# A fused recommendation tower: the last block's dense part moves from TensorE to ScalarE, one affine step from ScalarE to VectorE

## What was changed

1. `dense_of_last` is gone from TensorE. ScalarE, after its part of the last slot, copies block 3's part of `h1d` into PSUM banks 4 and 5 (two copies of 128x256), and the first layer of block 3 adds onto them. Both halves of each bank pair now start at column 0.
2. The third tile of block 2's affine step goes to VectorE, behind its last slot, and that tile is turned into a bank of its own (bank 1).
3. The `keep_clock(3)` ahead of block 2's `turn_out` becomes `keep_clock(1)`.

```diff
--- before.py
+++ after.py
@@ -193,7 +193,7 @@
         turn_bank = [[fp, fp]] * LAST + [[ps[:, 0, :], ps[:, 1, :]]]
         five_bank = [tp[:, 2 * P:3 * P]] * LAST + [ps[:, 3, 0:P]]
         o_last = [ps[:, 2, 0:MAXD // 2], tp[:, 0:MAXD // 2]]
-        on_bank = [[fp] * 3] * LAST + [[ps[:, 3, :], fp, ps[:, 0, :]]]
+        on_bank = [[fp] * 3] * (LAST - 1) + [[fp, fp, ps[:, 1, :]], [ps[:, 3, :], fp, ps[:, 0, :]]]
         l1_bank = [[fp] * 4] * LAST + [[ps[:, 4, :], ps[:, 4, :], ps[:, 5, :], ps[:, 5, :]]]
         l2_bank = [[fp] * 2] * (LAST - 1) + [[ps[:, 1, :]] * 2, [ps[:, 2, :], ps[:, 1, :]]]
         l3_bank = [tp[:, 3 * P:]] * (LAST - 1) + [ps[:, 1, 0:P], ps[:, 3, 0:P]]
@@ -219,8 +219,8 @@
             sem(n) for n in ("x_in", "g_done", "g_copied", "zclear", "za_ok", "zb_ok", "fa_t", "fb_t", "f_ok", "five_t", "five_ok")]
         o_done, o_bn, o_mv, o_sd, o_r, on_ok, z_t, z_c = [
             sem(n) for n in ("o_done", "o_bn", "o_mv", "o_sd", "o_r", "on_ok", "z_t", "z_c")]
-        hd_done, hd_ok, m1_done, hs_ok, h1_ok, m2_done, h2_ok, m3_done, y_ok, out_ok = [
-            sem(n) for n in ("hd_done", "hd_ok", "m1_done", "hs_ok", "h1_ok", "m2_done", "h2_ok", "m3_done", "y_ok",
+        hd_done, hd_ok, l1_ok, m1_done, hs_ok, h1_ok, m2_done, h2_ok, m3_done, y_ok, out_ok = [
+            sem(n) for n in ("hd_done", "hd_ok", "l1_ok", "m1_done", "hs_ok", "h1_ok", "m2_done", "h2_ok", "m3_done", "y_ok",
                              "out_ok")]
 
 
@@ -485,6 +485,11 @@
                     nc.vector.tensor_scalar(on[:, i * BLK:(i + 1) * BLK], o_last[h][:, at:at + BLK], omv[:, 0:1], ors[:, 0:1],
                                             ALU.subtract, ALU.mult).then_inc(on_ok, 1)
 
+            def affine_by_dve(k):
+
+                nc.vector.tensor_scalar(zn[:, 2, :], on_bank[k][2][:, 2 * BLK:3 * BLK], gl_c[:, 2:3], bl_c[:, 2:3],
+                                        ALU.mult, ALU.add).then_inc(zn_dve, 1)
+
             def add_dense(k):
                 dve.wait_ge(m1_done, k + 1)
                 if k == 0:
@@ -547,6 +552,8 @@
                     low_weights(n - WLM_SLOT)
                 if 0 <= n - 1 < N:
                     scale_rows(n - 1)
+            dve.wait_ge(z_t, LAST)
+            affine_by_dve(LAST - 1)
             turn_first(LAST, 0)
             turn_first(LAST, 1)
             turn_second(LAST)
@@ -556,10 +563,9 @@
             moments_of_last()
             scale_last()
             dve.wait_ge(z_t, LAST + 3)
-            nc.vector.tensor_scalar(zn[:, 2, :], on_bank[LAST][2][:, 2 * BLK:3 * BLK], gl_c[:, 2:3], bl_c[:, 2:3],
-                                    ALU.mult, ALU.add).then_inc(zn_dve, 1)
+            affine_by_dve(LAST)
             dve.wait_ge(m1_done, LAST + 2)
-            nc.vector.tensor_scalar(h1[:, 2:4, :], l1_bank[LAST][2][:, 2 * BLK:4 * BLK].rearrange("p (i b) -> p i b", i=2),
+            nc.vector.tensor_scalar(h1[:, 2:4, :], l1_bank[LAST][2][:, 0:2 * BLK].rearrange("p (i b) -> p i b", i=2),
                                     0.0, None, ALU.max).then_inc(h1_dve, 1)
             dve.wait_ge(m2_done, LAST + 2)
             nc.vector.tensor_scalar(h2[:, 1, :], l2_bank[LAST][1][:, BLK:2 * BLK], b2_c[:, 1:2], 0.0,
@@ -749,8 +755,8 @@
                     if n == HD[2 * i + 1]:
                         copy_hidden(i)
                 if n == N + 3:
-                    for i in range(3):
-                        affine(LAST - 1, i)
+                    affine(LAST - 1, 0)
+                    affine(LAST - 1, 1)
                 if n == N + 2:
                     std_of_out(LAST - 1)
                 k = block_at(n, 7, LAST - 1)
@@ -767,6 +773,11 @@
                         copy_five(block_at(n, FIVE_AT))
                     if block_at(n, THIRD_AT, LAST - 1) is not None:
                         copy_y(block_at(n, THIRD_AT, LAST - 1))
+
+            act.wait_ge(t_ok, N)
+            for i in (0, 2):
+                nc.scalar.activation(l1_bank[LAST][i][:, 0:2 * BLK].rearrange("p (i b) -> p i b", i=2),
+                                     h1d[:, i:i + 2, LAST * BLK:], ACT.Copy).then_inc(l1_ok, 1)
             copy_features(LAST, 0)
             copy_features(LAST, 1)
             copy_five(LAST)
@@ -971,23 +982,21 @@
                     last.then_inc(z_t, 1)
 
             def first_layer(k, i):
-                pe.wait_ge(z_c, 3 * k + 3)
+                pe.wait_ge(z_c, 3 * k + (3 if k < LAST - 1 else 2))
+                if k == LAST - 1:
+                    pe.wait_ge(zn_dve, 1)
                 for kk in range(3):
                     last = nc.tensor.matmul(fp[:, i * BLK:(i + 1) * BLK], w1_sb[:, kk, i * P:(i + 1) * P],
                                             zn[:, kk, :], start=(kk == 0), stop=(kk == 2))
                 return last
 
-            def dense_of_last():
-
-                for i in (0, 2):
-                    nc.tensor.matmul(l1_bank[LAST][i][:, i * BLK:(i + 2) * BLK], ident, h1d[:, i:i + 2, LAST * BLK:],
-                                     start=True, stop=False, skip_group_check=True)
-
             def first_layer_of_last():
+                pe.wait_ge(l1_ok, 2)
                 for kk in range(3):
-                    pe.wait_ge(*((z_c, 3 * LAST + 1 + kk) if kk < 2 else (zn_dve, 1)))
+                    pe.wait_ge(*((z_c, 3 * LAST + kk) if kk < 2 else (zn_dve, 2)))
                     for i in range(4):
-                        last = nc.tensor.matmul(l1_bank[LAST][i][:, i * BLK:(i + 1) * BLK], w1_sb[:, kk, i * P:(i + 1) * P],
+                        at = i % 2 * BLK
+                        last = nc.tensor.matmul(l1_bank[LAST][i][:, at:at + BLK], w1_sb[:, kk, i * P:(i + 1) * P],
                                                 zn[:, kk, :], start=False, stop=(kk == 2), skip_group_check=True)
                         if kk == 2 and i % 2:
                             last.then_inc(m1_done, 1)
@@ -1083,7 +1092,7 @@
                 if 0 <= n - 2 < N:
                     mix_rows(n - 2)
                 if n == N + 3:
-                    keep_clock(3)
+                    keep_clock(1)
                     turn_out(LAST - 1)
                 k = block_at(n, 8, LAST - 1)
                 if k is not None:
@@ -1153,7 +1162,6 @@
             out_of_last()
             second_layer(LAST - 1, 0)
             second_layer(LAST - 1, 1).then_inc(m2_done, 1)
-            dense_of_last()
             turn_out(LAST)
             third_layer(LAST - 1)
             first_layer_of_last()
```

## The computation

```python
e = stack([tbl_f[ids[:, f]] for f in range(26)], axis=1)      # 512 x 26 x 64
x = layer_norm(dense_t @ Wd.T, gd, bd)                        # 512 x 128
y = layer_norm(einsum('bnd,ed->bne', e, Ws), gs, bs)
y = layer_norm(einsum('bne,pn->bep', y, Wsi), gsi, bsi)       # 512 x 128 x 32
T = concatenate([x[:, None, :], swapaxes(y, 1, 2)], axis=1)   # 512 x 33 x 128
Z = einsum('bnd,bmd->bnm', T, T)
out = layer_norm(Z[:, TRIL_I, TRIL_J] @ Wl.T, gl, bl)         # 512 x 512
z = out * (arange(512) < 384)
h = concatenate([z, dense_t], axis=1)                         # 512 x 768
h = maximum(h @ W_top1 + b_top1, 0.0)                         # 512 x 512
h = maximum(h @ W_top2 + b_top2, 0.0)                         # 512 x 256
return h @ W_top3                                             # 512 x 1
```

## Baseline

| | |
|---|---|
| median of 3 runs | 170.07 us (169.26 to 170.26) |
| the profiled execution's own time | 170.21 us |
| its span in the trace | 168.4 us |
| mean granted TensorE clock | 0.99 of full speed |

### One profiled run, no edit

How to read it: one execution, slowest core, us unless ns; L and a number is a source line. 1 busy time by engine, 2 the same in 40 slices (tenths; PEclk the granted TensorE clock), 3 DMA queues, 4 the chain that set the end, 5 groups by cost and what they waited for, 6 DMA issues and landing times.

```text
span 168.4 us, 5280 instructions
## 1 busy us (share of the span) xinstructions
PE 153.8 (91%) x2163; PEld 119.5 (71%) x2163; DVE 114.7 (68%) x317; ACT 99.5 (59%) x291; POOL 99.5 (59%) x108
## 2 busy tenths in 40 slices
PE   7489987999997888898999999989979999989994
PEld 6185645776676767685789787668968877779983
DVE  2537964788979598738959687398685966974510
ACT  3202349788878566836886587468655866633231
POOL 3777777777777777777777777777777500000000
PEclk9999999999999879999999999999999999999999
DMA  4831641139211111111111111111111100000000
GB/s 133 282 94 23 213 155 23 33 43 312 45 28 27 23 35 27 29 26 27 31 28 31 32 27 23 34 24 27 31 27 24 34 4 0 6 2 4 0 0 0
DMA packets 6380, 8.29 MB, mean 49 GB/s; under 512 B 3154, under 2 KB 4051, under 8 KB 6228
## 3 DMA queue, kind: packets, MB, share of 16 engines
q0 software_dynamic: 3328, 3.41, 10.3%
q1 hardware_dynamic: 2740, 4.37, 8.0%
q10 hardware_dynamic: 288, 0.17, 0.5%
HBM read 7.95 MB, written 0.00 MB: 47 GB/s over the span
## 4 chain that ended last, share of the span: by engine, by line
POOL 53%; PE 24%; issue 17%; DMA 3%; ACT 1%; POOLq 1%; DVE 0%
POOL emb L283 53%; PE ps L859 2%; PE ps L845 2%; PE ps L1008 2%; DMA emb<-in_tables,idx 2%; PE ps L916 2%; PE ps L976 2%; PE ps L990 2%; PE ps L938 2%; PE ps L885 2%; PE ps L827 1%; PE ps L791 1%; PE ps L1000 1%; DMA ids_sb<-in_ids 1%; PE ps L1017 1%
## 5 line engine op out<-in xcount | busy, mean ns | idle before, releaser
L283 POOL DMA_INDIRECT emb<-in_tables,idx x104 | 99.3, 955 | 33.9 <-issue 31.1
L640 ACT ACTIVATE vsq<-ps 128x512 f32<-128x512 f32 x32 | 19.2, 599 | 15.0 <-PE ps L859 14.2
L845 PE MATMUL ps<-mix,es 128*64 128x64 f32 (+5 forms) x320 | 25.9, 284 | 0.0
L414 DVE TENSOR_REDUCE ss<-vsq 128x16 f32<-128x512 f32 x32 | 21.6, 676 | 4.9 <-ACT vsq L640 4.8
L845 PEld LDWEIGHTS ps<-mix,es 128*64 128x64 f32 x320 | 20.4, 138 | 5.4 <-issue 0.8
L859 PE MATMUL ps<-u,wg 64*128 64x128 f32 x256 | 22.9, 297 | 0.1
L827 PE MATMUL ps<-gram,et 128*128 128x128 f32 (+1 forms) x112 | 20.7, 303 | 2.0 <-ACT et L624 1.5
L390 DVE TENSOR_TENSOR qe<-ps,emb 128x256 f32<-128x256 f32 (+2 forms) x32 | 11.9, 371 | 15.3 <-PE ps L827 15.1
L424 DVE TENSOR_TENSOR T<-ps,r 128x512 f32<-128x512 f32 x32 | 21.8, 681 | 0.1
L859 PEld LDWEIGHTS ps<-u,wg 64*128 64x128 f32 x256 | 16.8, 186 | 4.0 <-issue 0.9
L885 PEld LDWEIGHTS ps<-T 128*32 128x32 f32 x1024 | 12.1, 111 | 10.5 <-issue 10.1
(11 more groups left out here) (137 smaller groups left out, 221.7 us busy)
## 6 DMA issues: line engine op xcount, KB each, us to landing
emb<-in_tables,idx POOLq DMA_INDIRECT x104, 2.5
wl_sb<-in_wlt SPq DMA_DIRECT2D x1, 1280.0 KB, 6.0
w_sb<-in_w SPq DMA_DIRECT2D x2, 512.0 KB
w_sb<-in_w SPq DMA_DIRECT2D x1, 768.0 KB
dn<-in_dense_t SPq DMA_DIRECT2D x1, 512.0 KB, 3.9
wsi_sb<-in_wsi_rows SPq DMA_DIRECT2D x1, 208.0 KB, 3.6
hot_sb<-in_hot SPq DMA_DIRECT2D x1, 160.0 KB
wd_sb<-in_wdt SPq DMA_DIRECT2D x1, 128.0 KB, 5.6
```

What stands on the lines that cost most here:

```text
L283: nc.gpsimd.indirect_dma_start(emb[:, c % NBUF, t, :], None, tables, bass.IndirectOffsetOnAxis(ap=idx[:, at:at + 1], axis=0),).then_inc(ga ...
L414: nc.vector.tensor_reduce(ss[:, m % 2, :], vsq[:, m % 2, :].rearrange("p (s q) -> p s q", s=WIN), AX.X, ALU.add).then_inc(ss_ok, 1)
L640: nc.scalar.activation(vsq[:, m % 2, :].rearrange("p (h c) -> p h c", h=2), vp[m % 2], ACT.Square).then_inc(sq_ok, 1)
L845: last = nc.tensor.matmul(up[D * h:D * h + D, PROJ * s0:PROJ * (s0 + ns)], es[:, c % 2, t, :], mix[:, t, at:at + ns, :].rearrange("p b q - ...
```

## Timing with the edit

About level: a run takes 0.43% less time than it did.

| | before | after |
|---|---|---|
| median of 22 runs each | 169.81 us (169.17 to 171.42) | 169.30 us (168.46 to 169.65) |
| the profiled execution's own time | 170.21 us | 169.18 us |
| its span in the trace | 168.4 us | 167.4 us |

The ratio after/before is 0.9957, with a 95% interval of 0.994 to 0.9973: the kernel is a little faster, by 0.46 to 1.02 us. That ratio is not the quotient of the two medians, which is 0.9970; the medians differ by 0.51 us, inside the interval. Forecast were 169.45 us and no more than 1% of difference.

The account below looks back on a forecast made before the run. TensorE was taken to bound the tail, apart from short waits at joints between engines. Gains of 0.28 + 0.34 = 0.62 us at two joints, taken from 170.07, gave 169.45 us, range 168.8 to 170.2 us.

Parts of the forecast that it names:

- Block 2's affine step: First joint: third tile on VectorE lets TensorE's first layer start up to 0.39 us earlier; 0.28 us counted as gain.
- The unread products: Ahead of block 2's turn, which waits for VectorE anyway: removal widens the 0.20 us gap by half a microsecond, saves nothing.
- Block 3's turn: Second joint: without identity products ScalarE's affine step begins about 159.70 instead of 160.04 us; 0.34 us gained, the chain follows.
- The two copies: On ScalarE, about 0.4 us each, falling where it waits for TensorE for over 2 us.
- The clock: Wider gap halves the granted clock, doubling 4.44 us of matmuls at 148 to 153 us: about 174 us; slower, chance 0.03.

## Review

### Why the prediction was right, and where it missed

Lengths of the tail are taken in the traces from one instruction just ahead of the changed code to the start of the last copy of y. The main cause of the outcome: two joints in the tail, where TensorE stood between one engine and the next, became shorter, and their gains add up. With block 3's dense part (two products with the identity) put back on TensorE alone, the tail was 20.92 us long; with block 2's third affine tile (a third of the scaling and shifting after its layer norm) put back on ScalarE alone, it was 20.95; in the changed kernel, 20.66; in the kernel before, 21.21. 0.26 + 0.29 = 0.55 us, all of the difference, and the medians of 22 runs moved from 169.81 to 169.30 us, 0.51 us. The medians of the kernels with one part put back lie between, 169.45 and 169.59 us, where the kernel before had 169.72 us over 35 runs; their differences alone are too small to tell the parts apart. That is a 300th of the time; everything ahead of the tail, 145 of 168 us, is untouched.

- **Block 2's affine step.** Forecast was that the first layer starts up to 0.39 us earlier, and that 0.28 us reach the end, because VectorE's transposes are close behind. The first layer started 0.36 us earlier and 0.29 us were passed on; the 0.07 us between went to the transposes, which the next turn now waits for (they end at 150.77 us and it starts at 150.82). The mechanism was right, but the prediction did not work out how much earlier the transposes would be, so that 0.28 came within 0.01 us is in part luck. It is 0.36 and not 0.39 because ScalarE's instructions overlap: three tiles of 0.46 us take 1.16 us and two 0.81, so one tile is worth 0.35 us. The Trainium skill (ScalarE: Activation LUTs, What ACT_TABLE_LOAD costs) says that back-to-back ACTIVATEs overlap by some 93 ns; the trace is close to it, with (3 x 0.461 - 1.16) / 2 = 0.11 us here and 0.08 us between two copies.
- **The unread products.** Forecast was that taking out two of the products whose results nobody reads saves nothing, since the turn behind them waits for VectorE. With them put back the tail was 20.66 us, the same to a hundredth, and the median 169.28 us against 169.30. The ratio of that run, 0.9983 (0.9962 to 1.0004), is too coarse to show it.
- **Block 3's turn.** This step missed in its size. The prediction said that ScalarE, busy with block 2's second layer until 159.69 us, sets the start of the affine step, which begins 0.34 us earlier, "and the rest of the chain follows it". The first half held but for its size: the affine step does start as soon as ScalarE takes it, but 0.45 us earlier, since ScalarE starts an instruction before the last has ended. Its two second-layer instructions take 0.37 us each and 0.62 together, and the affine step started at 158.83 us though they ended at 158.93. The second half failed: the chain did not follow ScalarE's affine step, but TensorE's own order, which is turn, block 2's third layer (0.53 us in the chain of waits), block 3's first layer. Counted from VectorE's scaling of the tiles, the turn started 0.54 us earlier, about the half microsecond forecast; but its third product waits for the third scaled tile, so its last load ended only 0.23 us earlier, and the third layer started 0.27 us earlier. The first layer started 0.53 us after it, as before. So the term was 0.27 us and not 0.34. With the third layer moved behind block 3's second layer, the first layer started 0.26 us earlier still and then waited for ScalarE. The chain of waits of the kernel before showed it: the third layer from 160.22 to 160.75 us, and the first layer from 160.75 on.
- **The two copies.** The estimate was 0.4 us each, in a wait of over 2 us. They took 0.38 us each and 0.68 together, and ScalarE waited 1.73 us after them. No run here shows what would happen if the two halves did not both start at column 0. The Trainium skill (PSUM — Partial Sum Buffer, The four PSUM rules) says that a ScalarE write leaves TensorE's has_written bits alone and that a later matmul adds only where a bit is set. The kernel's opening matmuls on banks 2 to 5 write columns 0 to 255 alone, which is a reason for that layout that was argued from the code and not tested.
- **The clock.** The way to a slower kernel was that the wider wait ahead of block 2's turn brings the granted clock down to one half, the 1.2 GHz level instead of 2.4. The wait did widen, from 0.20 to 0.64 us, but the clock stayed at 1.00:

```profile
145.00:150.00 5.00, 4.33 (x90) 3.71 (x91) 4.27 (x10) 2.93 (x9) 0.00 (x0) 1.00 0.02 7
```

  This is the stretch of the changed kernel with that wait in it: start:end, length, busy time of PE, PEld, DVE, ACT and POOL, and then the clock.
- **The sum.** Forecast were 0.62 us, the tail shows 0.55 and the medians 0.51. The time itself came out 0.15 us under the forecast of 169.45, and that it was so close is in part luck, as two errors work against each other: the kernel before has its median at 169.81 us over 22 runs and not at 170.07 as over the first three, 0.26 us lower, and the saving between the medians was 0.11 us smaller than forecast.

What stays open: with one profile a kernel, why the tail began at 144.45 to 144.91 us in the five kernels with changes and at 145.36 us in the one of before. The code ahead of it is the same in all, and the execution profiled before was 0.40 us above its kernel's median. The mean granted clock does not order them: the tails that began at 144.76 and 145.36 us had 0.99, those at 144.61 and 144.88 us 0.969. No run here was made to ask it.

### What to carry to other kernels

When an engine is relieved at a joint, follow its own program order too: what stands between the freed moment and the instruction of interest (here a 0.53 us layer of the block before) decides how much of the gain is passed on. When single profiles drift by as much as the change is worth, measure from one instruction ahead of the changed code to the last, in every trace; these lengths gave 20.66, 20.92 and 20.95 us and separated parts that the times of twelve runs could not. Filler work in front of a wait was free to keep and free to drop here, where it fitted into the wait and the clock row stayed at 1.00; look at both rows before dropping it elsewhere.

### What the runs showed of the hardware

- ScalarE started an instruction about 0.1 us before the last one ended, across kinds of instruction too: two of 0.37 us took 0.62 us, two copies of 0.38 us into PSUM took 0.68 us, and an affine tile behind the second-layer pair began 0.10 us before that pair's end. ScalarE was free a little earlier than its rows end.
- A product with one column of weights was not cheap on the path: block 2's third layer's four loads take 0.30 us, but block 3's first layer's loads started 0.53 us after the first of them, and 0.22 us of that is a wait of the weight path. Moved behind block 3's second layer, into a wait of 0.43 us, it still cost 0.13 us.
- A wait of TensorE's weight path of 0.64 us, in the stretch from 145 to 150 us where matmuls were busy for 4.33 us, left the granted clock at 1.00.
